# An xDeepFM kernel on one core: the rows of the field products and the dense inputs come back from DRAM as dumped halves

## The chip, the core and the metric

The kernel runs on one core of a Trainium2 chip. The metric is the device time of one execution, in microseconds (us). The core has five engines that run their own instruction streams and meet at semaphores: TensorE (PE, matmuls; its weight loads are shown as PEld), VectorE (DVE), ScalarE (ACT), GpSimd (POOL) and SyncE (SP, which here only issues DMAs), and 16 DMA engines between DRAM and the on-chip memory. PE writes its results to PSUM; all else lives in SBUF.

## What is computed

For 2048 samples with 26 categorical fields and 13 dense numbers:

```python
emb = tables[feat_idx, sparse]                    # 2048 x 26 x 32
linear_out = lin_sparse_w[feat_idx, sparse].sum(-1) + dense @ lin_dense_w
x0 = xk = emb
for w, bb in ((conv1_w, conv1_b), (conv2_w, conv2_b)):
    hp = jnp.einsum('bhd,bmd->bhmd', xk, x0).reshape(-1, h * M, E)
    xn = sigmoid(einsum('oi,bid->bod', w, hp) + bb)   # 128 maps
    xk, kept = xn[:, :64], xn[:, 64:]
cin_out = concat(kept).sum(-1) @ cin_w + cin_b
deep_x = concat([emb.reshape(-1, 26 * 32), dense])    # 845 wide
h1, h2, h3 = tanh layers of 1024, 512, 256
return linear_out + cin_out + deep_out + bias[0]
```

All is float32. The kernel gets that precision in two ways: plain f32 matmuls, which the trace shows as two passes each, and split numbers, where a value is kept as a rounded upper half and a remainder (the lower half) and each is multiplied in the faster format.

## The kernel before

**Tiles and steps.** 128 samples are a tile (16 tiles), and 8 of the 32 embedding positions are a step (4 steps in a tile, `sl` 0 to 3, 64 steps in all). `over_tiles` writes out the first tile and the last two, and loops over the 13 between.

**What a step does.** PE spreads x0's rows over 128 partitions into one of three PSUM slots `bc0` to `bc2` ("fills"); the others work from there. Three fills `K` (line 623) hold sums of field pairs: ACT squares them (line 806), PE contracts the squares with `w1s` in two halves, "first 0" and "first 1" (line 630), and ACT turns each half into `xk` and `r1` by three sigmoids (lines 810 to 812). The second layer needs 13 products of `xk` with field pairs: DVE multiplies (line 554), PE contracts each with `w2s` into `y2` (line 636, four matmul records a product), and ACT reads `y2` (line 816). Six of the 13 field pairs are spread by PE (line 616, `BY_PE`), seven by DMA: SP loads a row of `x0_rows` in DRAM 64 times over, two DMAs of 256 KB a pair (line 389).

**Where x0 comes from.** POOL gathers 26 rows of the table a tile into `emb` (line 443). ACT and POOL split `emb` into `halves` (lines 790 and 450). In each step PE turns a quarter of them (fill `T`, line 599, four matmuls) and ACT copies the result to `x0t` (line 793), which the fills of two steps later read. Once a tile, in step 2, PE also turns `emb` whole (fills `D`, line 608), ACT copies it to `deep_t` (lines 798 and 802), which holds all 2048 samples, and SP dumps it to `x0_rows` (lines 376 and 378).

**The order of a step** is a table, `STEP_WORK`: PE, ACT and the slots follow it. "of_last" are contractions of the step before's products, "of_this" those of the step's own.

```python
    ("fill", (("K", 0), ("K", 1), ("K", 2))),
    ("of_last", (9, 10, 11, 12)),
    ("fill", (("T", 0), ("D", 0), ("D", 1))),
    ("first", 0),
    ("fill", (3, 4)),
    ("of_this", (0, 1, 2)),
```

A fill takes the slots in turn, so PE waits in `slot_free` for whoever read the fill three places earlier: ACT for `K`, `T` and `D`, DVE for a product.

**After the steps** come three dense layers for four groups of 512 samples (line 750, 14 sums a group, 288 matmuls). The layer's inputs are split into `x_hi` (ACT, line 875) and `x_lo` (DVE, line 563) and so are the weights (lines 881 and 569). At the end PE adds all terms of the output in one row per group (lines 767 and 772), and ACT writes them out in four instructions (line 918).

Of the kernel before, what the change touches and what calls it, by code (L numbers as in the profile page):

```python
# [10 lines left out]
ALU = mybir.AluOpType  # L11
# [18 lines left out]
DEEP_ROWS = M * ROW + ND  # L30
LAST_E = M * ROW - (KD - 1) * P
LAST_K = LAST_E + ND
GROUPS = B // CHUNK

# [6 lines left out]
PER_GROUP = 14  # L41
PART = 16


ORDER = [3, 10, 4, 0, 7, 11, 5, 1, 8, 2, 9, 12, 6]
BY_PE = (3, 4, 7, 8, 9, 10)
# [20 lines left out]
LEFT = STEP_WORK[1][1]  # L67
SL_DEEP = 2
DEEP_PARTS = range(0, 4), range(4, KD)
SLOTS = 3  # L70
PRO_FILLS = 6
DUMPS = 2


def step_fills(sl, ahead):
# [4 lines left out]
    if ahead == 0 and sl >= STEPS - 2:  # L80
        fills = [use for use in fills if not is_t(use)]
    if ahead == 0 or sl != SL_DEEP:
        fills = [use for use in fills if not is_d(use)]
    return fills
# [4 lines left out]


def is_t(use):
    return isinstance(use, tuple) and use[0] == "T"
# [34 lines left out]
AHEAD = 6, 14, 20  # L127
assert AHEAD[-1] <= M

# [13 lines left out]
def build(nc, table, sparse, dense_t, lin_dense, pair_a, pair_b, diag_a, diag_b, w2rows, conv1_b, conv2_b,  # L143
          cin_w, scalars, W1, b1, W2, b2, W3, b3, deep_w, select, ident_f, out):
    with ExitStack() as ctx:
# [9 lines left out]
        deep_t = sb("deep_t", [P, KD, B])  # L155
# [4 lines left out]
        w_raw = [sb("w_raw0", [P, F1N // P, P])]  # L160
# [5 lines left out]
        cwd = sb("cwd", [LAST_K, 1])  # L166
# [18 lines left out]
        da = deep_t[0:M, 0:2, :].rearrange("p k b -> p (k b)")[:, 0:M * P]  # L185
        db = deep_t[0:M, 2:4, :].rearrange("p k b -> p (k b)")[:, 0:M * P]
        diag = deep_t[0:M, 4, 0:P]
# [8 lines left out]
        emb = sc("emb", [P, 2 * PER_GROUP, ROW])  # L196
        halves = sc("halves", [P, D, 2, 2, PART], F32R)
        idr = sc("idr", [P, P], F32R)
# [5 lines left out]
        xb = [sc(f"xb{i}", [P, COLS]) for i in range(len(BY_DMA))]  # L204
        x0t = [sc(f"x0t{i}", [P, CHUNK], F32R) for i in range(STEPS)]
        xk = [sc(f"xk{i}", [P, COLS]) for i in range(2)]
        r1 = sc("r1", [P, STEPS, CHUNK])
        r2 = sc("r2", [P, STEPS, CHUNK])
        cin.close()

        x_hi = sb("x_hi", [P, KD, CHUNK], F32R)
        x_lo = sb("x_lo", [P, KD, CHUNK], F32R)
        w_raw.append(sb("w_raw1", [P, F1N // P, P]))
        w_hi = [sb(f"w_hi{i}", [P, F1N // P, P], F32R) for i in range(2)]
        w_lo = [sb(f"w_lo{i}", [P, F1N // P, P], F32R) for i in range(2)]
# [9 lines left out]
        x0_rows = nc.dram_tensor("x0_rows", (TILES, M * ROW, P), F32, kind="Internal").ap()  # L225

        idx_loaded = sem("idx_loaded")
# [14 lines left out]
        sp_held = sem("sp_held")  # L242
        gathered = sem("gathered")
        high_made = sem("high_made")
        low_made = sem("low_made")
        lin_done = sem("lin_done")
        x0t_copied = sem("x0t_copied")
        deep_copied = sem("deep_copied")
        dumped = sem("dumped")
# [14 lines left out]
        x_high = sem("x_high")  # L264
        x_low = sem("x_low")
# [33 lines left out]
        GATHERED = 16 * M  # L299
        FOLDS = 2  # L300
        SUMS = STEPS - 1 + FOLDS


        def part_view(i, c):
            return halves[:, c:D:2, :, i, 0:PER_GROUP].rearrange("p (s q) g m -> p s q g m", q=Q)

        def numbers(c):
            return emb[:, :, 0:D].rearrange("p (g m) (s c q) -> p c s q g m", m=PER_GROUP, c=2, q=Q)[:, c, :, :, :, :]
# [670 lines left out]
```

## Time and profile before

| | |
|---|---|
| median of 3 runs | 1643.35 us (1642.67 to 1645.44) |
| the profiled execution, its own time | 1643.9 us |
| its span, first to last instruction | 1642.1 us |
| PE busy | 1568.1 us (95%), 6840 matmul records |
| DVE / ACT / POOL busy | 1143.1 (70%) / 704.7 (43%) / 765.0 (47%) us |
| until PE's first matmul | 49.2 us |
| dense layers, first matmul to the last sum | 1363.7 to 1631.6 us |
| DMA | 277.6 MB, 169 GB/s over the span, 192 GB/s between 73 and 1350 us |

A row of the chain of waits or of a timeline gives its start and its length in us; a row may merge several instructions (x12), and [n <-X] at its end is the idle time before it and what ended it. PE's records overlap: a matmul of 0.6 us is followed by the next after some 0.22 us, so what PE spends on a block is read from start to start.

### The profile page before, as it was taken

The page shows a single profiled execution, that of the slowest core. Times are in us where ns is not written, and L with a number is a line of the kernel's source. Part 1 is how long each engine was busy: PE and PEld are TensorE (multiplying, and loading weights), DVE is VectorE, ACT ScalarE, POOL GpSimd, SP SyncE. Part 2 cuts the span into 40 slices and gives each one's busy share as a digit, 9 for nine tenths or more (in the row PEclk, how much of TensorE's full clock was granted, in tenths as well). Part 3 has the DMA queues.
Part 4 walks back from the last instruction along what each step waited for, and adds up shares of the span by engine and source line. Part 5 has one row for each costly group of instructions (what it writes and reads, how often), then busy time and mean ns, then how long its engine had stood idle before and what let it go on. Part 6 is the DMA issues. An engine that isn't in the chain of part 4 may idle for free.

```text
span 1642.1 us, 23407 instructions
## 1 busy us (share of the span) xinstructions
PE 1568.1 (95%) x6840; PEld 681.8 (42%) x6840; DVE 1143.1 (70%) x992; ACT 704.7 (43%) x981; POOL 765.0 (47%) x631
## 2 busy tenths in 40 slices
PE   0699999999999999999999999999999997999998
PEld 0233333333333333333333333333333336787886
DVE  3187878787878787878787878787878783434432
ACT  1344444343434444444443444343444424444543
POOL 7647474757474746565655655764742010000000
PEclk9899999999999999999999999999999999999999
DMA  4588788888887888888888888888887762232231
GB/s 93 117 195 198 191 197 193 197 192 191 192 195 194 193 192 195 194 187 193 195 195 194 192 194 193 189 195 193 196 194 194 187 148 91 90 102 87 88 107 39
DMA packets 111802, 277.59 MB, mean 169 GB/s; under 512 B 26035, under 2 KB 46803, under 8 KB 111703
## 3 DMA queue, kind: packets, MB, share of 16 engines
q1 hardware_dynamic: 98456, 270.11, 65.2%
q0 software_dynamic: 13312, 7.06, 5.2%
q8 instruction: 19, 0.31, 0.1%
q14 instruction: 15, 0.12, 0.0%
HBM read 270.03 MB, written 7.04 MB: 169 GB/s over the span
## 4 chain that ended last, share of the span: by engine, by line
PE 94%; POOL 2%; DVE 1%; ACT 1%; issue 1%; DMA 0%; ACTq 0%; DVEq 0%; POOLq 0%
PE y L636 45%; PE xn L630 21%; PE bc L750 16%; PE bc L616 5%; PE bc L623 3%; PE bc L599 2%; POOL emb L443 2%; PE bc L608 1%; DVE xb L554 0%; ACT sq L806 0%; DVE hp L554 0%; DVE x_lo L563 0%; PE xn L767 0%; DMA sum<-sparse 0%; DMA emb<-table,idx_stage 0%
## 5 line engine op out<-in xcount | busy, mean ns | idle before, releaser
L554 DVE TENSOR_TENSOR hp<-bc,xk 128x1024 f32<-128x1024 f32 x384 | 448.8, 1219 | 264.7 <-PE bc L616 264.7
L554 DVE TENSOR_TENSOR xb<-xb,xk 128x1024 f32<-128x1024 f32 x448 | 581.1, 1354 | 24.7 <-ACT xk L811 24.7
L443 POOL DMA_INDIRECT emb<-table,idx_stage x416 | 495.8, 1192 | 146.2 <-issue 132.5
L636 PE MATMUL y<-xb,w2s 128*64 128x512 f32 x1792 | 423.6, 599 | 0.3 <-ACT r L816 0.3
L630 PE MATMUL xn<-sq,w1s 128*128 128x512 f32 x768 | 364.9, 612 | 5.6 <-ACT sq L806 3.4
L636 PE MATMUL y<-hp,w2s 128*64 128x512 f32 x1536 | 368.2, 600 | 0.0
L806 ACT ACTIVATE sq<-bc 128x1024 f32<-128x1024 f32 x192 | 182.8, 1027 | 261.6 <-PE bc L623 261.6
L810 ACT ACTIVATE xk<-xn,bias 64x512 f32<-64x512 f32 x128 | 87.3, 682 | 377.9 <-PE xn L630 377.9
L458 POOL TENSOR_TENSOR r<-r 128x512 f32<-128x512 f32 x96 | 148.9, 1551 | 144.4 <-ACT r L816 98.7
L630 PEld LDWEIGHTS xn<-sq,w1s 128*128 128x128 f32 x768 | 137.3, 192 | 183.9 <-issue 147.9
L636 PEld LDWEIGHTS y<-xb,w2s 128*64 128x64 f32 x1792 | 117.1, 136 | 214.3 <-issue 188.0
L450 POOL TENSOR_TENSOR halves<-emb,halves 128x448 fp32r<-128x448 f32 x32 | 58.9, 1861 | 288.6 <-ACT halves L790 288.6
L636 PEld LDWEIGHTS y<-hp,w2s 128*64 128x64 f32 x1536 | 99.0, 136 | 185.7 <-issue 172.8
L586 DVE TENSOR_TENSOR h_lo<-h_raw,h_hi 128x512 fp32r<-128x512 f32 x48 | 33.2, 692 | 142.7 <-ACT h_hi L908 142.7
L616 PEld LDWEIGHTS bc<-x0t,sel 32*128 32x128 f32 x768 | 36.7, 181 | 150.8 <-issue 57.7
L616 PE MATMUL bc<-x0t,sel 32*128 32x512 f32 x768 | 96.9, 495 | 1.0 <-DVE hp L554 1.0
L750 PE MATMUL bc<-x_hi,w_hi 128*128 128x512 f32 (+1 forms) x224 | 88.5, 395 | 8.4 <-DVE w_lo L569 8.4
L599 PE MATMUL bc<-idr,halves 128*128 128x128 f32 x256 | 43.1, 293 | 51.6 <-POOL halves L450 49.2
L906 ACT ACTIVATE h_raw<-bc,bd 128x512 f32<-128x512 f32 x48 | 33.0, 688 | 133.8 <-PE bc L750 133.8
L812 ACT ACTIVATE r<-xn,bias 64x512 f32<-64x512 f32 x128 | 87.4, 683 | 3.2
L750 PE MATMUL bc<-x_hi,w_lo 128*128 128x512 f32 (+1 forms) x224 | 88.1, 393 | 0.0
L811 ACT ACTIVATE xk<-xn,bias 64x512 f32<-64x512 f32 x128 | 87.2, 681 | 1.6
(63 smaller groups left out, 1057.7 us busy)
## 6 DMA issues: line engine op xcount, KB each, us to landing
xb<-x_rows SPq DMA_DIRECT2D x896, 256.0 KB, 4.8
w_raw<-W SPq DMA_DIRECT2D x32, 448.0 KB, 3.2
w_raw<-W SPq DMA_DIRECT2D x16, 512.0 KB, 3.2
emb<-table,idx_stage POOLq DMA_INDIRECT x416
x_rows<-deep_t SPq DMA_DIRECT2D x16, 384.0 KB
w_raw<-W SPq DMA_DIRECT2D x8, 256.0 KB, 2.6
hp<-select SPq DMA_DIRECT2D x2, 512.0 KB, 4.9
x_rows<-deep_t SPq DMA_DIRECT2D x16, 45.0 KB
```

Of the source, the lines that this page charges most:

```text
L443: nc.gpsimd.indirect_dma_start(out=emb[:, m, :], out_offset=None, in_=table, in_offset=bass.IndirectOffsetOnAxis(ap=idx_stage[:, m:m + 1], ...
L458: nc.gpsimd.tensor_tensor(r[:, 0, :], r[:, 0, :], r[:, sl, :], ALU.add).then_inc(step, 1)
L554: nc.vector.tensor_tensor(product(n)[:, :], x[:, :], xk[sl % 2][:, :], ALU.mult).then_inc(multiplied, 1)
L599: last = nc.tensor.matmul(bc[slot][:, q * P:(q + 1) * P], halves[:, d:d + 2, :, :, :].rearrange("p c g i m -> p (c g i m)"), idr[:, :], st ...
L616: last = nc.tensor.matmul(bc[slot][:, c * CHUNK:(c + 1) * CHUNK], sel[rows, ORDER[n], :], x[rows, :], start=True, stop=True)
L630: last = nc.tensor.matmul(xn[:, :], w1s[:, k, :], sq[k][:, cols], start=(k == 0), stop=(k == K1 - 1))
L636: last = nc.tensor.matmul(y2[H * c:H * c + H, :], w2s[:, ORDER[n], :], src[:, c * CHUNK:(c + 1) * CHUNK], start=(n == 0), stop=(n == PAIRS ...
L750: last = nc.tensor.matmul(bc[a % 2][:, 0:CHUNK], w[a % 2][part, k, :], x[part, at, :], start=(k == 0 and i == 0), stop=(k == rows - 1 and ...
L806: nc.scalar.activation(sq[k][:, :], bc[slot][:, :], ACT.Square).then_inc(squared, 1)
L810: nc.scalar.activation(xk[slot][0:H, cols], xn[0:H, :], ACT.Sigmoid, bias=bias1[0:H, :])
L811: nc.scalar.activation(xk[slot][H:P, cols], xn[0:H, :], ACT.Sigmoid, bias=bias1[0:H, :]).then_inc(xk_made, 1)
L812: nc.scalar.activation(r1[H * c:H * c + H, sl, :], xn[H:P, :], ACT.Sigmoid, bias=bias1[H:P, :]).then_inc(xn_read, 1)
```

## The change

- **x0's rows by DMA.** The fills `T`, `halves` and the split by POOL go. `deep_t` shrinks to one tile; of each `D` fill ACT makes two copies, `deep_t` (full) and `deep_halves` (rounded), and DVE subtracts them for the lower half. SP dumps `deep_t` as before and both halves to a new DRAM tensor, `x0_halves`. In each step ACT issues four DMAs, `load_rows`, that bring x0t's rows of two steps ahead (26 rows of 2 KB each). The fields are grouped by 16, not 14, and the products' order (`ORDER`, `BY_PE`) follows.
- **The step's table.** `D` is in step 1 and in three fills; fills 3 and 4 stand ahead of "first 0"; five contractions stand in "of_last" and five in the last block.
- **Dense layers.** `x_hi` and `x_lo` have their own memory and are loaded from `x0_halves` and `dense_halves` in 16 DMAs a group: for group 0 in step 2 of the last tile, for the others in the second layer of the group before. The first weights are split at the start.
- **Start.** Tile 0's indices are wrapped first, tile 0 is turned in three parts as its fields land, and its rows go through the same dump and reload.
- **End.** The terms of the dense numbers, of the linear part and of `sum1` are added in the last step; one ACT instruction writes the output row.

```diff
-PER_GROUP = 14
-ORDER = [3, 10, 4, 0, 7, 11, 5, 1, 8, 2, 9, 12, 6]
-BY_PE = (3, 4, 7, 8, 9, 10)
+PER_GROUP = 16
+ORDER = [0, 1, 2, 3, 8, 4, 5, 9, 6, 7, 10, 11, 12]
+BY_PE = (3, 4, 6, 7, 9, 10)
...
-    ("of_last", (9, 10, 11, 12)),
-    ("fill", (("T", 0), ("D", 0), ("D", 1))),
+    ("of_last", (8, 9, 10, 11, 12)),
+    ("fill", (("D", 0), ("D", 1), ("D", 2))),
+    ("fill", (3, 4)),
     ("first", 0),
-    ("fill", (3, 4)),
     ("of_this", (0, 1, 2)),
+    ("fill", (6, 7)),
     ("first", 1),
-    ("fill", (7, 8)),
-    ("of_this", (3, 4)),
     ("fill", (9, 10)),
-    ("of_this", (5, 6, 7, 8)),
+    ("of_this", (3, 4, 5, 6, 7)),
...
-SL_DEEP = 2
-DEEP_PARTS = range(0, 4), range(4, KD)
+SL_DEEP = 1
+DEEP_PARTS = range(0, 3), range(3, KD - 1), range(KD - 1, KD)
...
+        def load_rows(eng, t, sl, c):
+            first = sl * STEP_D + c * Q
+            for half in range(2):
+                rows = x0_halves[bass.ds(t, 1), half, :, :].rearrange("t (m e) b -> (t m) e b", e=ROW)
+                start = H * c + half
+                eng.dma_start(x0t[sl][start:start + 2 * M:2, :].bitcast(F32),
+                              rows[:, first:first + Q, :].rearrange("m d b -> m (d b)")).then_inc(x0_loaded[sl % 2], 16)
...
+            def turned_deep(slot, part):
+                ks = DEEP_PARTS[part]
+                rows = rows_of(ks)
+                src = bc[slot][rows, 0:len(ks) * P].rearrange("p (k b) -> p k b", b=P)
+                nc.scalar.activation(deep_t[rows, ks[0]:ks[-1] + 1, :], src, ACT.Copy).then_inc(deep_copied, 1)
+                nc.scalar.activation(deep_halves[rows, 0, ks[0]:ks[-1] + 1, :], src, ACT.Copy).then_inc(deep_rounded, 1)
...
+                            if what == 0 and (sl < 2 or ahead > 0):
+                                if sl == SL_DEEP + 1:
+                                    act.wait_ge(halves_dumped, t * (16 * HALF_DUMPS) + 16 * HALF_DUMPS)
+                                    act.sem_inc(act_held, 1)
+                                for c in range(2):
+                                    load_rows(act, t + (sl + 2) // STEPS, (sl + 2) % STEPS, c)
                             act.wait_ge(k_contracted, k_contracted_by(s, what))
...
                         spread_by_dma(t, sl, i)
+                        if i == 2 and sl == SL_DEEP + 1 and ahead > 0:
+                            dump_halves(t + 1)
+                    if sl == SL_DEEP and ahead > 0:
+                        dump(t + 1)
+                    if sl == 2 and ahead == 0:
+                        sp.wait_ge(dense_dumped, 64)
+                        load_x(0, 0, 1)
...
                         nc.vector.tensor_tensor(product(n)[:, :], x[:, :], xk[sl % 2][:, :], ALU.mult).then_inc(multiplied, 1)
-                        if n == 8 and sl == 1 and ahead > 0:
+                        if n == 3 and sl == SL_DEEP and ahead > 0:
+                            dve.wait_ge(gathered, t * GATHERED + GATHERED)
                             sum_linear(t + 1)
+                        if n == 7 and sl == SL_DEEP and ahead > 0:
+                            dve.wait_ge(deep_rounded, t * DEEP_N + 2 * DEEP_N)
+                            for ks in DEEP_PARTS:
+                                lower_deep(ks)
```

PE's row in the first tile where `emb` is turned, before (`y` is the contraction of products, `xn` that of squares, `bc<-x0t,sel` a pair's fill; the first row is of_last):

```order
L636 MATMUL y<-xb,w2s 64x512 x4
L599 MATMUL bc<-idr,halves 128x128 x4
L608 MATMUL bc<-idf,emb 128x128 x6
L608 MATMUL bc<-idf,emb 90x128
L630 MATMUL xn<-sq,w1s 128x512 x3
L616 MATMUL bc<-x0t,sel 128x512 x4
```

The same place now:

```order
L725 MATMUL y<-xb,w2s 64x512 x4
L697 MATMUL bc<-idf,emb 128x128 x6
L697 MATMUL bc<-idf,emb 90x128
L705 MATMUL bc<-x0t,sel 128x512 x4
L719 MATMUL xn<-sq,w1s 128x512 x3
L725 MATMUL y<-xb,w2s 64x512 x6
```

The turning of x0 (`halves`) is gone, and the fills of pairs 3 and 4 moved from behind the contraction of the squares to right behind the turning of `emb`.

ACT's row at that place before, from the squares of step 2 on:

```order
L806 ACTIVATE sq<-bc 128x1024 x3
L816 ACTIVATE r<-y,bias 128x512
L793 ACTIVATE x0t<-bc 128x512
L798 ACTIVATE deep_t<-bc 128x4x128
L798 ACTIVATE deep_t<-bc 128x2x128
L802 ACTIVATE deep_t<-bc 90x128
L810 ACTIVATE xk<-xn,bias 64x512
```

And now, behind the read of `y` in step 1:

```order
L892 ACTIVATE deep_t<-bc 128x384
L893 ACTIVATE deep_halves<-bc 128x384
L892 ACTIVATE deep_t<-bc 128x384
L893 ACTIVATE deep_halves<-bc 128x384
L892 ACTIVATE deep_t<-bc 90x128
L893 ACTIVATE deep_halves<-bc 90x128
L364 DMA x0t<-x_halves 26x512 x4
L900 ACTIVATE xk<-xn,bias 64x512
```

One copy went (x0t), three came (the rounded ones), and four DMAs stand between the copies and the reading of `xn`; those four stand at that place in every step.

## Rows read from the trace of the kernel before

**Rows 1.** The page: shares of the chain that ended last, by engine.

```profile
PE 94%; POOL 2%; DVE 1%; ACT 1%; issue 1%; DMA 0%; ACTq 0%; DVEq 0%; POOLq 0%
```

**Rows 2.** Window of all steps: length, busy time of each engine, clock, DMA share, GB/s.

```profile
73.00:1350.00 1277.00, 1275.67 (x5549) 453.36 (x5551) 1012.55 (x842) 552.63 (x764) 714.22 (x577) 1.00 0.82 192
```

**Rows 3.** Chain of waits through a step that turns emb: start, length, who, records.

```profile
355.76 0.59 PE bc L599 x4
356.35 0.79 PE bc L608 x7
...
359.72 0.43 PE bc L616 x3
...
366.08 1.87 PE y L636 x8
...
368.39 3.58 PE y L636 x16
```

**Rows 4.** Chain of waits, the last tile: squares' contraction with and without T ahead.

```profile
1303.12 2.62 PE xn L630 x6
...
1322.48 2.77 PE xn L630 x6
```

**Rows 5.** Timeline of ACT in the step of rows 3.

```profile
355.81 0.69 ACT L816 ACTIVATE r<-y,bias 128x512 f32<-128x512 f32 x1 [1.20 <-PE y L636]
356.39 0.60 ACT L793 ACTIVATE x0t<-bc 128x512 fp32r<-128x512 f32 x1
356.95 0.87 ACT L798 ACTIVATE deep_t<-bc 128x512 f32 x2
357.70 0.27 ACT L802 ACTIVATE deep_t<-bc 90x128 f32 x1
```

**Rows 6.** Timeline of SP at the start: the first 14 loads of xb.

```profile
57.04 8.85 SPq L389 DMA_DIRECT2D xb<-x_rows  x14
```

**Rows 7.** Windows: one with the dump of emb, one without (columns as rows 2).

```profile
358.00:361.40 3.40, 3.40 (x15) 1.09 (x15) 2.64 (x2) 1.52 (x3) 2.58 (x3) 1.00 1.00 242
371.00:391.00 20.00, 20.00 (x90) 7.04 (x88) 15.05 (x14) 8.13 (x11) 16.42 (x14) 1.00 0.82 193
```

**Rows 8.** DMA issues: count, size of one, median us from issue to landing.

```profile
xb<-x_rows SPq DMA_DIRECT2D x896, 256.0 KB, 4.8
```

**Rows 9.** Chain of waits at the start.

```profile
7.59 1.13 POOL emb L443
...
15.26 3.28 POOL emb L443
...
44.44 1.90 ACT halves L790 x2
...
53.70 2.75 ACT sq L806 x3
...
72.86 4.54 PE xn L630 x6
...
89.65 0.89 PE bc L623 x6
```

**Rows 10.** Timeline of ACT and POOL behind the last step.

```profile
1355.43 0.69 ACT L816 ACTIVATE r<-y,bias 128x512 f32<-128x512 f32 x1 [13.76 <-PE y L636]
...
1358.87 0.78 POOL L463 TENSOR_TENSOR sum<-r 128x128 f32<-128x128 f32 x1
```

**Rows 11.** Chain of waits: the bulk of the first and of the second group's dense sums.

```profile
1363.71 62.04 PE bc L750 x264
...
1432.15 60.30 PE bc L750 x264
```

**Rows 12.** Timeline of the end.

```profile
1631.61 1.90 PE L767 MATMUL xn<-sum,cw 128*1 128x512 f32 x16
...
1635.90 1.06 PE L772 MATMUL xn<-idf,lin_sum 128*1 128x128 f32 x32
...
1637.08 2.79 ACT L918 ACTIVATE orow<-xn,bias_out 1x512 f32<-1x512 f32 x4 [4.68 <-PE xn L772]
```

More of the change, by code:

```diff
@@ L72 @@
 DUMPS = 2
+HALF_DUMPS = 3
 def step_fills(sl, ahead):
@@ L123 @@
 assert TILE_FILLS % SLOTS == 0 and PRO_FILLS % SLOTS == 0
-AHEAD = 6, 14, 20
+AHEAD = 8, 16, 23
 assert AHEAD[-1] <= M
+ROW_LOADS = 4
+FIRST_FIELDS = range(0, 12), range(12, 24), range(24, M)
+assert all((ks[-1] + 1) * P <= (fields[-1] + 1) * ROW for ks, fields in zip(DEEP_PARTS, FIRST_FIELDS[:-1]))
 def feature_pairs():
@@ L159, in build @@
         idf = sb("idf", [P, P])
-        w_raw = [sb("w_raw0", [P, F1N // P, P])]
+        w_raw = [sb(f"w_raw{i}", [P, F1N // P, P]) for i in range(2)]
         bd1 = sb("bd1", [P, F1N // P])
@@ L195, in build @@
         idx_stage = sc("idx_stage", [P, M], I32)
[L196 to L198 removed]
+        emb = sc("emb", [P, M, ROW])
+        deep_t = sc("deep_t", [P, KD, P])
+        deep_halves = sc("deep_halves", [P, 2, KD, P], F32R)
         sel = sc("sel", [P, NU, P], F32R)
@@ L299, in build @@
         GATHERED = 16 * M
+        DEEP_N = len(DEEP_PARTS)
         FOLDS = 2
         SUMS = STEPS - 1 + FOLDS
[L304 to L308, printed above, removed]
         def over_tiles(eng, tile):
@@ L324, in over_groups, with rows_of @@
             group(GROUPS - 1, False, True)
-        X_AFTER = {F1N // P + i: range(2 * i, min(2 * i + 2, KD)) for i in range(-(-KD // 2))}
+        def rows_of(ks):
+            return slice(0, LAST_E if ks[-1] == KD - 1 else P)
         def x_tile(k):
@@ new lines, in dump_first @@
+            def dump_first(part):
+                sp.wait_ge(deep_lowered, part + 1)
+                hold()
+                k, k_end = DEEP_PARTS[part][0], DEEP_PARTS[part][-1] + 1
+                if k_end < KD:
+                    for i in range(2):
+                        sp.dma_start(x0_halves[0, i, k * P:k_end * P, :].rearrange("(k p) b -> p k b", p=P),
+                                     deep_halves[:, i, k:k_end, :].bitcast(F32)).then_inc(first_halves, 16)
+                    sp.dma_start(x0_rows[0, k * P:k_end * P, :].rearrange("(k p) b -> p k b", p=P),
+                                 deep_t[:, k:k_end, :]).then_inc(first_rows, 16)
+                else:
+                    sp.dma_start(x0_halves[0, :, k * P:M * ROW, :].rearrange("i p b -> p i b"),
+                                 deep_halves[0:LAST_E, :, k, :].bitcast(F32)).then_inc(first_halves, 16)
+                    sp.dma_start(x0_rows[0, k * P:M * ROW, :], deep_t[0:LAST_E, k, :]).then_inc(first_rows, 16)
@@ new lines, in load_x @@
+            def load_x(g, part, parts):
+                loads = []
+                for i, x in enumerate((x_hi, x_lo)):
+                    for k in range(KD):
+                        rows = P if k < KD - 1 else LAST_E
+                        src = x0_halves[bass.ds(g * (CHUNK // P), CHUNK // P), i, k * P:k * P + rows, :]
+                        loads.append((x[0:rows, k, :].bitcast(F32).rearrange("p (t b) -> p t b", b=P),
+                                      src.rearrange("t p b -> p t b")))
+                    loads.append((x[LAST_E:LAST_K, KD - 1, :].bitcast(F32), dense_halves[i, :, bass.ds(g * CHUNK, CHUNK)]))
+                for dst, src in loads[part * X_LOADS // parts:(part + 1) * X_LOADS // parts]:
+                    sp.dma_start(dst, src).then_inc(x_loaded, 16)
@@ L393, in tile @@
                     s = t * STEPS + sl
-                    if sl == SL_DEEP + 1 and ahead > 0:
-                        dump(t + 1)
                     for i, n in enumerate(BY_DMA):
@@ L594, in _ @@
         def _(pe):
-            def turn_x0(slot, sl):
-                for q in range(Q):
-                    d = sl * STEP_D + 2 * q
-                    last = nc.tensor.matmul(bc[slot][:, q * P:(q + 1) * P],
-                                            halves[:, d:d + 2, :, :, :].rearrange("p c g i m -> p (c g i m)"),
-                                            idr[:, :], start=True, stop=True)
-                last.then_inc(filled, 1)
             def turn_deep(slot, ks):
-                rows = emb[:, 0:M, :].rearrange("p m e -> p (m e)")
+                rows = emb[:, :, :].rearrange("p m e -> p (m e)")
                 for at, k in enumerate(ks):
```

421 lines of the change are left out of this document (220 added, 201 removed).

## The prediction, made before the changed kernel ran

> **What bounds the kernel now.** I read the chain of waits first: 94% of it is PE [rows 1]. The window over all steps says that it is PE's own work and no wait: 1275.7 of 1277 us busy, at the full clock, while DVE is at 79%, ACT at 43% and DMA at 0.82 [rows 2]. So in the steps only what PE executes, and new waits of PE, change the time. Outside them PE waits in three places: 49 us at the start for the gathers and for what is made of them [rows 9], 8.4 us between the steps and the dense layers [rows 10, 11], and some 5 us at the end, when ACT writes the output [rows 12]. A step takes 20.0 us, a tile 80.6 us (three steps, and one that also turns emb in 0.79 us [rows 3]).
>
> **The change, part by part.** Sums are made against the profiled execution's own time, 1643.9 us; the median of the runs is 0.5 us lower.
>
> **Fill T goes.** PE spends 0.59 us on it [rows 3]. The contraction of the squares right behind it takes 2.62 us, and 2.77 us where no T is ahead of it [rows 4], so T costs 0.59 + 2.62 - 2.77 = 0.44 us. Of the 62 in the steps the one in step 0 lies under a wait; 61 x 0.44 = 26.8 us less. ACT's copy of 0.60 us and POOL's and ACT's splits go too, on engines with room: nothing.
>
> **One block of contractions fewer.** 8 contraction records take 1.87 us and 16 take 3.58 us [rows 3]: 0.214 us each and 0.16 us a block. A step had four blocks (16, 12, 8, 16 records) and will have three (20, 12, 20). 62 steps x 0.16 = 9.9 us less.
>
> **The wait behind the turning of emb.** Before, the contraction of the squares (2.6 us) stood between fills D and the fills of pairs 3 and 4, and hid ACT's copies. Now pairs 3 and 4 come right behind D and take the slots of D0 and D1, so PE waits until ACT has made both copies of both. ACT must first read y2, which it can begin 0.05 us after the last contraction; 0.58 us later it starts the next instruction [rows 5]. Two copies of 768 columns together took 0.87 us, the next starting after 0.75 us [rows 5]; two copies of 384 columns are 768 too. So D1's rounded copy is done 0.05 + 0.58 + 0.75 + 0.87 = 2.25 us behind the contractions. PE needs 0.79 us for the turning [rows 3] and waits 1.5 us. 15 tiles turn emb so: 15 x 1.5 = 22.5 us more. With no overlap between ACT's instructions it is 2.43 - 0.79 = 1.65 us and a hand-over; if ACT read y2 only later in its pipeline or the copies overlapped more, 1.2 us: 18 to 30 us in all. This is the term that eats most of the gain.
>
> **Row loads on ACT.** Four DMAs in each step, between y2's read and the reading of xn. No DMA of ACT is in the trace; SP's 14 took 8.85 us, 0.63 us each [rows 6]. After the contractions of "of_last", PE needs a pair of fills 0.43, squares 2.77, 12 records 2.73, fills 0.44: it wants xn free 6.4 us later. ACT needs 0.63 (y2), 4c and three reads of xn, 2.1 us (at y2's 0.69 each [rows 5]). With c = 0.63 us it is done at 5.2 us, or, as the reads must wait for the squares at 3.2 us, at 5.3: hidden. The cover is gone at c = 0.9 us. In the step that turns emb ACT is 1.9 us later, but so is PE. The loads land some 12 us before the K fills that read them; a load of 256 KB lands in 4.8 us [rows 8], these are 52 KB. Taken at nothing.
>
> **Dumps and DMA.** A tile moves 192 GB/s x 80.6 us = 15.5 MB [rows 2]; the dump of the halves adds 0.86 MB and the row loads 0.83 MB. At the 242 GB/s that a full stretch shows [rows 7], 17.2 MB take 71 us of an 80 us tile: room is left. SP issues the dump in step 2 after DVE's subtraction behind product 7 of step 1; I place that at some 18 us into step 1, the landing at 23 to 24, and ACT's wait for it at 28. PE's turning needs the gathers 25 us into the tile; POOL, at 714 of 1277 us [rows 2], has less to do than before. DVE gets three subtractions in step 1 (some 1.4 us) on top of 16 us in a step of 21.6: product 10 must be done before fill K2 of the next step, and I find it 1 us ahead. Nothing, up to 1 us a tile.
>
> **Start.** emb was complete at 44.4 us and the squares began at 53.7 [rows 9]. The first gather can start some 3 us earlier, as one tile's indices are loaded and wrapped and not sixteen, and one gather took 3.3 us in place of 1 beside work of DVE that goes [rows 9]. Behind the last field's landing now stand: a turning, two copies of 0.27 us [rows 5], a subtraction, a dump of some 2.8 us, a reload of some 3 us, 8 us in all in place of 9.3. Squares 5.5 us earlier, and step 0 (16.8 us to the next K fills [rows 9]) has its fills of pairs 3 and 4 under a wait: 6 us less (3 to 8).
>
> **Last step.** The 16 loads of x, 3.4 MB in pieces of 512 B, are issued by SP in step 2 of the last tile, ahead of xb's loads for step 3. At 242 GB/s [rows 7] they hold the queue for 14 us. SP's queue is free of step 2's own loads about 9 us into that step, so the next step's first pair lands at some 26 to 27 us, where DVE is ready for it at 20.5 by my count, and the two others behind it. DVE has some slack until fills 3 and 4, so it is 3 to 6 us late, and it sets that step's end: 5 us more. The moved terms (row of sum1 0.9, dense 0.9, linear 1.0 us) delay its fills by 2 us: 2 more.
>
> **Into the dense layers.** PE stopped at 1355.3, just ahead of ACT's read of y2, and began at 1363.7 [rows 10, 11], and its first 264 records took 62.04 us where the next group's took 60.30 [rows 11]: 8.4 + 1.7 us. Now the first sum's operands lie ready, and it runs at once (21 records of 0.23 us, 4.8 us). The second needs its weights split, into memory that the steps used: behind POOL's last addition at 1359.65 [rows 10], some 2.2 us on ACT and DVE (an estimate from their speed: 896 columns each at the pace of rows 5 and a little more). It starts at 1361.9, where it started at 1370.1: 8.2 us less. The loads of x for the next group share the queue with the weights; 4.3 MB in 28 us is close to what it carries: 1 us more (0 to 8).
>
> **End.** Three terms go from the end, half of 1.9, 0.9 and 1.0 us, and three of four output instructions (2.79 to 0.69 us) [rows 12]: 4.8 us less.
>
> Sum: -26.8 - 9.9 + 22.5 - 6 + 5 + 2 - 8.2 + 1 - 4.8 = -25.2 us: **1618.7 us**, or 1618 beside the median; I give 1619.
>
> **The rivals.**
>
> A. *The copies are covered.* If PE's wait behind the turning is 0.3 us and not 1.5, 18 us more are won: 1601. Against it: the slots' order makes PE wait for D1's rounding, and no row shows ACT copying faster. Chance 0.1.
>
> B. *ACT's DMAs cost more than SP's, and the change is slower.* From c = 0.9 us on, each of the 46 steps without the turning that issue loads (62, less 15 and the first) loses 4c - 3.6 us, since PE finds xn unread. At c = 1.04 us the whole gain of 25 us is gone, and beyond it the kernel is slower; at 1.13 us, what POOL's first gather took to issue [rows 9], 46 x 0.9 = 42 us: 1661. For it: ACT's are a third engine's, not seen. Against it: they are SP's kind. Chance 0.12.
>
> C. *Small pieces are slow.* The loads of x read 512 B at a time. The stretch with the dump in it, 858 pieces of 512 B, moved 242 GB/s at a share of 1.00, the same per share as 193 at 0.82 [rows 7], but these were written to DRAM. If pieces read from DRAM take double, 14 us become 28: the last step waits 14 us more, and in each of the three other groups x comes some 5 us late: 1619 + 29 = 1648. Chance 0.08. The Trainium skill (Perfetto Trace Analysis, DMA Optimizations) has the rule for this: transfers under 2 KB carry a heavy overhead each. By it C would be the case; the trace does not agree for writes of 512 B, and no row here reads such pieces.
>
> D. *Late by a chain.* DVE's subtractions, or the dump that ACT waits for in step 2, come 1 to 1.5 us too late in each tile: 15 to 22 us, 1634 to 1641. For it: the margins, 1 us at fill K2 and some 4 us at ACT's wait, are my own counting over two steps. Chance 0.15.
>
> **How the numbers follow.** My own case, 0.55, holds 1606 to 1630: the wait at 1.2 to 2.0 us (-4.5, +7.5), last step and dense layers 3 less to 7 more, start 2 less to 3 more. With A and most of D the range is 1600 to 1640; B and C are mostly left out. A measurement here can tell about 0.2%, 3.3 us, from no change. Faster by more: my case, A, most of D and the mild part of B: 0.80. Within: the upper end of D, a part of B and of C, 0.07. Slower: B and C, 0.13.
>
> **What would show it.** In the changed kernel's chain of waits: PE rows of a step that sum to 19.4 us with three blocks of y; a wait of PE for deep_halves of 1.5 us, 15 times; ACT's four DMAs within 2.5 us and no PE wait for r in the other steps; the xb products of the last step waiting for a DMA by some 5 us; dense sums from right behind the last contraction, with a gap of some 2 us behind the first sum. I am wrong if a step without the turning is not 0.6 us shorter, or if PE waits for anything else once a step.

## The result, and where the time went

| | before | changed |
|---|---|---|
| median of 8 runs each, us | 1644.61 (1642.67 to 1645.95) | 1633.59 (1631.63 to 1636.30) |
| ratio to before, 95% interval | | 0.9934 (0.9923 to 0.9945) |
| span of the profiled execution, us | 1642.1 | 1630.5 |

The kernel became 11.0 us faster; 25 us were forecast. The page of the changed kernel: the chain by engine, and the landing of xb.

```profile
PE 91%; ACT 2%; POOL 2%; issue 1%; SPq 1%; DMA 1%; ACTq 1%; DVE 1%; POOLq 0%; DVEq 0%
...
xb<-x_rows SPq DMA_DIRECT2D x896, 256.0 KB, 6.8
```

PE had 94% of the chain before [rows 1] and has 91% now. SPq and ACTq (SP and ACT issuing DMAs) and DMA have 1% each where they had none or 0%, and ACT has 2% where it had 1%: these are the new waits. A load of xb lands 6.8 us after its issue, 4.8 before [rows 8].

The steps are numbered 0 to 63, and PE makes the K fills once in each, so they serve as marks by which the two executions can be laid side by side (us):

| stretch | before | changed | difference | forecast |
|---|---|---|---|---|
| start of the span to the K fills of step 1 | 89.6 | 84.9 | -4.7 | -6 |
| from there to the K fills of step 62 (61 steps) | 1228.3 | 1217.3 | -11.0 | -14 |
| from there to the last contraction of y | 37.4 | 51.6 | +14.2 | +7 |
| from there to the end of the dense sums | 276.3 | 270.9 | -5.4 | -7 |
| the terms of the output, and the end | 10.5 | 5.7 | -4.8 | -5 |

**The steps.** The chain of waits of the changed kernel, from the K fills of a step that turns emb to the next ones (start, length, who, records):

```profile
404.40 0.90 PE bc L712 x4
405.30 4.44 PE y L725 x20
409.75 0.49 PE bc L697 x3
...
411.67 0.39 ACT deep_halves L893
...
412.11 0.50 PE bc L705 x2
412.61 2.77 PE xn L719 x6
415.38 2.73 PE y L725 x12
...
421.76 4.44 PE y L725 x20
426.20 0.90 PE bc L712 x6
```

The T fill of [rows 3] is gone, y stands in three blocks, and the step takes 426.20 - 404.40 = 21.80 us. Steps without a turning take 19.34 to 19.37, where they took 19.95. Behind the turning PE stands while ACT copies: D1's rounded copy ends at 412.06. The list of waits has PE's idle time there (us in total, times, longest):

```profile
PE bc L705 <- ACT deep_halves L893: 21.8, 15, 1.5
```

ACT in an ordinary step (timeline: start, length, then the idle time before it):

```profile
371.07 0.69 ACT L906 ACTIVATE r<-y,bias 128x512 f32<-128x512 f32 x1 [2.06 <-PE y L725]
371.20 3.57 ACTq L364 DMA_DIRECT2D x0t<-x_halves  x4
375.05 0.68 ACT L900 ACTIVATE xk<-xn,bias 64x512 f32<-64x512 f32 x1 [3.29 <-PE xn L719]
```

Four issues take 3.57 us, 0.89 each. They begin while the read of y2 still runs. The squares' contraction ended at 374.23; ACT begins to read xn 0.8 us after that, is done at 377.13, and PE wants xn free at 377.39. The row loads are hidden by 0.26 us.

**The last two steps.** The chain there:

```profile
1309.33 0.59 SPq L459
...
1321.70 0.61 SPq L459
...
1325.50 9.05 DMA xb<-x_rows
...
1341.28 7.15 PE y L725 x20
...
1349.40 4.47 PE y L725 x20
```

and the windows (length, busy time of PE, PEld, DVE, ACT, POOL, then clock, DMA share, GB/s):

```profile
1305.00:1325.00 20.00, 20.00 (x88) 6.78 (x86) 14.01 (x12) 5.43 (x8) 5.46 (x4) 1.00 1.05 253
1325.00:1335.00 10.00, 7.31 (x58) 1.73 (x54) 2.88 (x3) 0.69 (x1) 1.27 (x1) 0.73 1.06 241
1329.70:1346.60 16.90, 12.77 (x34) 3.21 (x36) 13.94 (x13) 0.00 (x0) 0.00 (x0) 0.50 0.77 184
```

SP issues the 16 loads of x in 13 us, the DMA engines are full, and xb of the last step lands late. PE waits for DVE, and for 16.9 us its granted clock is 0.50, the lower of its two levels (1.2 of 2.4 GHz): a block of 20 records takes 7.15 us where 20 take 4.44.

**The start.** The chain again: the first gather, the last field landing, the dump, the reload, the squares, the K fills.

```profile
4.46 1.10 POOL emb L534
...
35.06 3.06 DMA emb<-table,idx_stage
...
42.23 2.35 DMA x_halves<-deep_halves
44.67 1.62 ACTq L364
...
49.55 2.86 ACT sq L896 x3
...
84.92 0.89 PE bc L712 x6
```

**The dense layers.** Their second sum and the second group, in the chain:

```profile
1359.70 4.44 PE bc L854 x18
...
1422.38 61.32 PE bc L854 x264
```

The second sum starts at 1359.70, 5.8 us behind the last contraction (1353.87). But 264 records take 61.32 us where they took 60.30 [rows 11].

### The profile page after: what moved, and what is told of

It reads as the page before. It is cut to its first block, busy times and chain, and to the rows that moved or that the text cites. A ratio compares the mean times of both kernels' runs of the same rounds, so it can differ in the third digit from the quotient of the medians.

```text
span 1630.5 us, 23599 instructions
## 1 busy us (share of the span) xinstructions
PE 1543.6 (95%) x6584; PEld 657.9 (40%) x6584; DVE 1107.8 (68%) x1017; ACT 641.8 (39%) x904; POOL 796.0 (49%) x600
## 4 chain that ended last, share of the span: by engine, by line
PE 91%; ACT 2%; POOL 2%; issue 1%; SPq 1%; DMA 1%; ACTq 1%; DVE 1%; POOLq 0%; DVEq 0%
PE y L725 45%; PE xn L719 22%; PE bc L854 15%; PE bc L705 5%; PE bc L712 3%; POOL emb L534 1%; SPq L459 1%; ACT deep_halves L893 1%; ACTq L364 1%; DMA xb<-x_rows 1%; PE bc L697 0%; SPq L465 0%; ACT sq L896 0%; ACT deep_t L892 0%; PE xn L777 0%
## 5 line engine op out<-in xcount | busy, mean ns | idle before, releaser
L534 POOL DMA_INDIRECT emb<-table,idx_stage x416 | 601.7, 1446 | 146.6 <-issue 130.4
L666 DVE TENSOR_TENSOR xb<-xb,xk 128x1024 f32<-128x1024 f32 x448 | 551.1, 1275 | 32.9 <-ACT xk L901 22.5
L725 PE MATMUL y<-xb,w2s 128*64 128x512 f32 x1792 | 438.4, 604 | 3.5 <-DVE xb L666 3.5
L719 PE MATMUL xn<-sq,w1s 128*128 128x512 f32 x768 | 369.6, 618 | 4.4 <-ACT sq L896 2.2
L900 ACT ACTIVATE xk<-xn,bias 64x512 f32<-64x512 f32 x128 | 87.3, 682 | 421.0 <-PE xn L719 373.6
L545 POOL TENSOR_TENSOR r<-r 128x512 f32<-128x512 f32 x96 | 123.5, 1293 | 243.8 <-ACT r L902 157.6
L725 PEld LDWEIGHTS y<-hp,w2s 128*64 128x64 f32 x1536 | 104.9, 137 | 200.1 <-issue 165.4
L906 ACT ACTIVATE r<-y,bias 128x512 f32<-128x512 f32 x64 | 44.0, 687 | 160.6 <-PE y L725 160.6
L854 PE MATMUL bc<-x_lo,w_hi 128*128 128x512 f32 (+1 forms) x224 | 88.2, 394 | 0.0
```

What stands on the lines that cost most here:

```text
L534: nc.gpsimd.indirect_dma_start(out=emb[:, m, :], out_offset=None, in_=table, in_offset=bass.IndirectOffsetOnAxis(ap=idx_stage[:, m:m + 1], ...
L545: nc.gpsimd.tensor_tensor(total, r[:, 0, :] if sl == 1 else total, r[:, sl, :], ALU.add).then_inc(step, 1)
L666: nc.vector.tensor_tensor(product(n)[:, :], x[:, :], xk[sl % 2][:, :], ALU.mult).then_inc(multiplied, 1)
L719: last = nc.tensor.matmul(xn[:, :], w1s[:, k, :], sq[k][:, cols], start=(k == 0), stop=(k == K1 - 1))
L725: last = nc.tensor.matmul(y2[H * c:H * c + H, :], w2s[:, ORDER[n], :], src[:, c * CHUNK:(c + 1) * CHUNK], start=(n == 0), stop=(n == PAIRS ...
L854: last = nc.tensor.matmul(bc[a % 2][:, 0:CHUNK], w[a % 2][part, k, :], x[part, at, :], start=(k == 0 and i == 0), stop=(k == rows - 1 and ...
```

## The experiments

"Before" ran beside each group of them, at 1644.3 to 1645.4 us; ratios are to it.

| run | what differs from the changed kernel | us | ratio (95%) |
|---|---|---|---|
| e1 | squares' contraction behind the turning | 1610.93 | 0.9798 (0.9780 to 0.9815) |
| e2 | x loads four a step in tile 14 | 1624.08 | 0.9877 (0.9860 to 0.9893) |
| e3 | e1 and e2 | 1604.02 | 0.9759 (0.9741 to 0.9778) |
| e4 | four blocks of y again | 1639.25 | 0.9965 (0.9953 to 0.9978) |
| e5 | ACT's row loads in halves | 1911.94 | 1.1626 (1.1605 to 1.1647) |
| e6 | e3, row loads on SP | 1601.32 | 0.9743 (0.9728 to 0.9758) |
| e7 | e3, output terms behind the first dense sum | 1603.60 | 0.9752 (0.9738 to 0.9765) |
| e8 | second weight pair 68 KB higher | 1633.94 | 0.9932 (0.9917 to 0.9947) |
| e9 | x loads last in SP's queue | 1626.97 | 0.9892 (0.9877 to 0.9908) |
| e10 | x loads issued by POOL | 1630.42 | 0.9912 (0.9897 to 0.9927) |
| e11 | e3, e6 and e7, 32 bytes of padding | 1597.68 | 0.9721 (0.9707 to 0.9734) |
| e12 | 96 bytes of padding | 1626.93 | 0.9892 (0.9876 to 0.9907) |
| e13 | e11 with 96 bytes | 1593.39 | 0.9695 (0.9682 to 0.9708) |

### e1: the cover put back

```diff
     ("fill", (("D", 0), ("D", 1), ("D", 2))),
-    ("fill", (3, 4)),
     ("first", 0),
+    ("fill", (3, 4)),
     ("of_this", (0, 1, 2)),
```

> The changed kernel with the contraction of the squares put back between the turning of emb and the fills of pairs 3 and 4; nothing else. My theory (PE waits there for ACT's copies, 1.66 us in each of 15 tiles): the step that turns emb goes from 21.80 to about 20.15 us, the others stay at 19.36, and the time falls by 25 us, to about 1609. Rival (DVE needs pairs 3 and 4 early, and the new place saved it a wait): steps grow, since the products of 3 and 4 start 2.8 us later; PE waits for DVE's products in each step and the time falls by less than 10 us or rises.

Measured: 22.7 us less than the changed kernel. The turning step, in the chain:

```profile
406.13 0.92 PE bc L697 x7
407.05 2.58 PE xn L719 x6
```

No wait behind the turning; those steps take 20.07 to 20.48 us, 20.23 on the mean, in place of 21.80: 15 x 1.57 = 23.6 us. Three other steps are some 0.5 us longer, so the 61 steps take 22.4 us less. The start was 2.4 us later in this profiled execution (K fills of step 1 at 87.3), as it was in several of the runs, with the landing of the gathers. The wait term is shown, in place and in size.

### e2, e3: the x loads moved away

```diff
-                    if sl == 2 and ahead == 0:
-                        sp.wait_ge(dense_dumped, 64)
-                        load_x(0, 0, 1)
+                    if ahead == 1:
+                        if sl == 0:
+                            sp.wait_ge(dense_dumped, 64)
+                        load_x(0, sl, 4)
```

> The changed kernel, but the 16 loads of x for the first dense group are issued four a step over the four steps of the tile before the last, in place of all in step 2 of the last tile. My theory (they hold SP and the DMA queue ahead of the last step's xb loads): the last two steps, 51.6 us now, take about 40, and the time falls by 11 to 12 us, to about 1622; DVE's 9 us wait for xb goes. Rival (the last step is long because of the three terms that were moved into it and DVE's own chain): 51.6 us fall to 49 at best, and the time by under 3 us. A third way: four loads a step delay xb in the tile before, and what is won is given back there.

> Both edits, the contraction between and the early loads of x. If the two causes are apart: the sum of the two gains, about 1597 us. If the shorter tile leaves DMA no room (its share is 0.9 already in the changed kernel), xb's loads become the bound and 5 to 10 us of the sum are missing.

Measured: e2 is 9.5 us faster than the changed kernel. The stretch from the K fills of step 62 to the last contraction takes 41.3 us in place of 51.6, and the tile before pays 0.4 us. So x's loads cost 10.3 us where they stood. e3 has nearly both gains: 29.6 us, where the two measured singly add up to 32.2 and I expected 37. Its start was 2.5 us later than the changed kernel's, and some steps take 19.8 to 20.5 us. The rival for such a loss, a DMA queue without room, is not what makes them: e6 moves the same bytes and nearly all of them vanish.

### e4: the fourth block

```diff
     ("first", 1),
+    ("of_this", (3, 4)),
     ("fill", (9, 10)),
-    ("of_this", (3, 4, 5, 6, 7)),
+    ("of_this", (5, 6, 7)),
```

> The changed kernel with the last block of contractions cut in two again: products 3 and 4, then the fills of 9 and 10, then 5, 6 and 7. Four blocks a step as in the kernel before. My theory (each block costs 0.16 us beside its records): a step takes 19.52 in place of 19.36 us and the time rises by 10 us, to about 1644. Rival (a block costs nothing, and what a step won beyond the 0.44 us of fill T came from elsewhere): no change, 1634.

A piece of its chain, the last two blocks of a step:

```profile
384.64 1.87 PE y L726 x8
...
386.95 2.73 PE y L726 x12
```

1.87 + 2.73 = 4.60 us in place of 4.44 for the 20 in a row. A step is 0.15 us longer (19.51, 21.94), as forecast: 9.1 us in the 61 steps. Only 5.7 us show in the median, as the last two steps take 3.4 us less (48.2). That is not the block's doing: DVE's last product comes no earlier there, but PE's granted clock is low for 10.2 us and not for 17.

### e5, e6: what ACT's issues cost

e5 issues each row load as two of 13 rows, e6 moves all to SP.

```diff
-                start = H * c + half
-                eng.dma_start(x0t[sl][start:start + 2 * M:2, :].bitcast(F32),
+                for m in (0, M // 2):
+                    start = H * c + half + 2 * m
+                    eng.dma_start(x0t[sl][start:start + M:2, :].bitcast(F32),
```

> The changed kernel, but each of ACT's four row loads a step is issued as two DMAs of 13 rows in place of one of 26; the same bytes and the same pieces. In the changed kernel ACT's four take 3.57 us a step (0.89 us each), and they end just in time for the reading of xn. If an issue costs ACT's instruction stream a fixed time per DMA, ACT is 3.5 us late in each step: 46 to 61 steps x 3.5 = 161 to 214 us more, 1795 to 1848 us, and PE waits for r (the read of xn) once a step. If the cost goes by rows or bytes, eight halves take as long as four wholes and the time stays at 1634. If ACT's sequencer runs far enough ahead that issues don't hold up the reading of xn at all, it also stays, though the profile shows 7 us of issues.

> The version of e3 (squares' contraction behind the turning, x loads early), but SP issues all row loads, behind the last xb load of a step, and ACT none. If the row loads on ACT cost nothing because they are hidden, the time stays at that of e3, 1604 (1602 to 1607), steps of 19.35 and 20.16 us. If ACT's issues still cost PE something here and there (e3 has a step of 19.8 to 19.9 every 16 or so, and some turning steps of 20.3 to 20.5 in place of 20.16), those go: 1601 to 1602. If SP's own queue is what the kernel hangs on (14 loads of 0.6 us and now 4 more, 11 us of a 19.4 us step), xb lands late and DVE is late: 1610 or more.

e5 came out 278 us above the changed kernel, and beyond the 214 that I had given as the most. Its ACT timeline in one step:

```profile
434.66 7.27 ACTq L365 DMA_DIRECT2D x0t<-x_halves  x8
```

its chain there:

```profile
440.41 0.48 PE bc L706 x4
...
444.36 5.49 PE xn L720 x6
```

and a window with that wait in it (columns as above):

```profile
442.00:450.00 8.00, 5.64 (x10) 2.08 (x10) 2.46 (x3) 2.17 (x4) 6.32 (x6) 0.60 0.92 185
```

A DMA of 13 rows costs ACT 0.91 us, one of 26 rows 0.89: the price is per DMA. PE waits 3.4 us (440.89 to 444.31), about what the forecast says, 3.7 more issuing less the 0.26 of slack. The rest is the clock. In the window with the wait the granted clock is 0.60, mostly the lower level, and the six records that take 2.77 us elsewhere take 5.49. Over the 61 steps PE is idle 167 us longer than in the changed kernel, within the 161 to 214 that I gave; its clock is low for 232 us, which at half speed costs up to 116. The two make up the 278. A step takes 24.5 us on the mean, not 20.0. The Trainium skill (TensorE: Matmul & The Clock Gate, Part 1) says that the clock halves when the engine has been idle; the trace agrees here. Not every wait has that price: the fifteen of 1.45 us in the changed kernel's steps left the granted clock at 1.00 (window 100 to 1300).

In e6, SP's row for the same four loads:

```profile
367.80 3.73 SPq L364 DMA_DIRECT2D x0t<-x_halves  x4
```

0.93 us each: ACT is not a dearer place to issue, this kind of DMA costs more than one of xb (0.63 us, [rows 6]). With ACT free the turning steps take 20.07 us each and the scattered longer ones nearly vanish; the 61 steps take 4.5 us less than in e3, the median is 2.7 lower. The last two steps take 1.7 us more: before its last fills PE waits 1.64 us in both kernels, but only in e6 did the clock go down behind it, for 3.4 us.

### e7: the terms out of the last step

```diff
-                            if final:
-                                ...
-                                add_term(cwd[:, :], dense_rows, start=True)
-                                add_linear()
...
+                    if is_first and a == 0:
+                        ...
+                        add_term(cwd[:, :], dense_rows, start=True)
+                        add_linear()
+                        add_term(cw1[:, :], sum1)
```

> The version of e3, but the three terms of the output that the change moved into the last step (dense numbers 0.96 us, linear part 0.98, sum1 0.97) stand behind the first dense sum, where PE waits 0.86 us for the second weights. The last step loses 2.9 us if all three are on the path there (the first two stand ahead of the fills of pairs 3 and 4, for which DVE waits, the third between two blocks of y with nothing to wait for), the dense part gains 2.9 - 0.86 = 2.0: 0.9 us less in all, 1603. From the K fills of step 62 to the last y: 38.4 us in place of 41.3. If the last step is bound by DVE alone, the terms there were free, that stretch stays at 41.3 less 0.97, and the time is 1605.

```profile
1311.53 8.73 PE y L726 x40
1320.26 5.00 PE bc L847 x21
1325.26 0.96 PE xn L778 x8
1326.22 0.98 PE xn L786 x32
1327.21 0.86 PE xn L778 x8
```

The stretch is 38.36 us (1281.90 to 1320.26) as expected, 2.8 less than in e3: all three terms lay on the path of the last step. From the K fills of step 62 to the end of the span e7 takes 317.3 us and e3 318.1. The medians, 0.4 us apart, can't show a gain of that size; the traces do.

### e9, e10: queue or bandwidth

e9 issues the x loads of group 0 in step 3 (`sl == 3`), behind the last xb; e10 has POOL issue them, behind its second `add_up` of r2 in the last tile:

```diff
+                if ahead == 0:
+                    ...
+                    load_x(pool, 0, 0, 1, x_first)
                 add_up(t, 3, r1, r1_step, xn_read, 2, sum1)
```

> The changed kernel, but SP issues the 16 x loads of group 0 one step later, behind the last xb load of the whole program. In the changed kernel the last two steps take 51.6 us, in e2 (x loads spread over the tile before) 41.3, which costs one us elsewhere. Theory: xb of the last step comes late because the x loads stand ahead of it, in SP's queue (13 us of issuing) and in the DMA engines (3.7 MB, 15 us at 242 GB/s). Then here nothing delays xb: 41.3 us again. The x loads are issued from some 1318 on, in 10 to 13 us, and land at 1335 to 1340 at 242 GB/s; the first dense sum begins at some 1343.5, so they are just in time: 1623 to 1624. If they land later than that, each us late is a us more. If the order in the queue were not the matter, the time would stay at 1634.

> The changed kernel, but POOL issues the 16 x loads of group 0, at the same time as SP did (the beginning of step 62), and SP none, so that SP's queue is free for xb while the bytes still compete. If SP's issuing (13 us in which no xb load starts) is what makes xb late, the last two steps fall from 51.6 to 41.3 us: 1623. If it is the bandwidth (3.7 MB of x beside 3.7 MB of xb a step, at some 240 GB/s), xb is as late as before, and the time stays at 1634. Between the two: the x loads take 15 us of the DMA engines, the steps leave 18% of them free, so with both streams at once xb is late by 15 less some 6 us, and the last two steps take 46 to 48 us: 1628 to 1630.

e10, POOL's timeline (the first seven of its 16 issues), the chain, and the window of the low clock:

```profile
1310.11 5.31 POOL L378 DMA_DIRECT2D x_hi<-x_halves  x7
```

```profile
1321.00 13.73 DMA xb<-x_rows
...
1338.06 5.56 PE y L728 x20
```

```profile
1336.90:1340.20 3.30, 2.94 (x10) 1.09 (x12) 2.63 (x4) 0.00 (x0) 0.00 (x0) 0.50 1.04 247
```

e9, SP's timeline, the chain, and a window:

```profile
1327.23 7.03 SPq L459 DMA_DIRECT2D x_hi<-x_halves  x7
```

```profile
1340.94 4.87 DMA x_lo<-dense_halves
...
1345.94 24.27 PE bc L854 x97
```

```profile
1335.00:1341.00 6.00, 6.00 (x34) 1.68 (x32) 4.39 (x4) 0.00 (x0) 0.00 (x0) 1.00 1.20 274
```

DVE's last products in the changed kernel, in e10 and in e2 (timelines):

```profile
1344.78 2.35 DVE L666 TENSOR_TENSOR xb<-xb,xk 128x1024 f32<-128x1024 f32 x2
```

```profile
1345.34 1.23 DVE L669 TENSOR_TENSOR xb<-xb,xk 128x1024 f32<-128x1024 f32 x1 [0.63 <-DMA xb<-x_rows]
```

```profile
1339.48 2.35 DVE L667 TENSOR_TENSOR xb<-xb,xk 128x1024 f32<-128x1024 f32 x2
```

With SP's queue free but the same bytes moving (e10), the stretch is 1302.74 to 1349.06, 46.3 us: of the 10.3 half comes back (5.2; the medians show 3.2), half stays (5.1). That is the middle case that I had written for e10, but not for its reason. Counted from the K fills of step 62 (1302.25, 1302.67 and 1304.27), DVE is done with its last product at 44.9 us in the changed kernel, at 43.9 in e10 and at 37.6 in e2. So with SP free the first three products of the last step come 5 us earlier, but the later ones wait for bandwidth (an xb took 13.7 us to land), and in the end 1.0 us is won. The rest of the 5.2 is the clock: in e10 PE waits about as long in all, but mostly in one piece of 4.50 us, the clock is low for 3.4 us and not for 17, and the last contraction ends 2.5 us behind DVE's last product, not 6.7. Bandwidth is thus the larger part of the delay. Whether SP's own time or the place behind x in its queue held up the first products, e10 can't tell apart.

With the loads behind the last xb (e9), nothing delays xb (41.2 us), but the last x lands 2.8 us after PE wants it.

### e8, e11, e12, e13: where the buffers lie

e8 moves w_hi1 and w_lo1 behind h3. The others put one tensor ahead of the steps' buffers:

```diff
+        pad = sb("pad", [P, 24])
         cin = ExitStack()
```

(8 columns in e11, 24 in e12 and e13).

> The changed kernel, with the second pair of split weights (w_hi1, w_lo1) put behind h3 in SBUF and not ahead of h_raw and h_hi, 65 KB higher. In the changed kernel the matmuls of the dense sums follow each other after 0.2286 us where they use the first pair and after 0.2343 us where they use the second, against 0.2276 us in the kernel before; 1 us a group. If where the buffers lie sets this, the odd sums change, at best to 0.228: 264 matmuls of a group in 60.3 us in place of 61.3, 4 us less, 1630. If it is the parity itself (the PSUM bank, or what ACT and DVE do beside an odd sum) nothing changes: 1634, 0.2286 and 0.2343.

> e3 (squares' contraction behind the turning, x loads early) with e6 (row loads on SP) and e7 (terms of the output behind the first dense sum) together, and 32 bytes of padding in SBUF ahead of all buffers of the steps and of the second pair of weights, which puts them on multiples of 64 bytes (they lie at 32 more now; in the kernel before all weights, x and h lie at 32 more; in the changed one the first pair and x at 0, the second pair and h at 32). e6's gain over e3 (2.7 us, part of it in the start) and e7's 0.9 add up: 1600. If the alignment is what spaces the matmuls of the odd sums at 0.2343 us, a group's 264 matmuls go from 61.3 to 60.3 us and the time is 1596; if not, 61.3 stays.

> The changed kernel with nothing but 96 bytes of padding in SBUF ahead of the buffers of the steps and of the second pair of weights. By each sum's spacing so far: where weights and the moving operand start at the same place modulo 128 bytes the matmuls follow each other after 0.227 to 0.229 us (kernel before, all at 32: 0.2276 and 0.2267; changed kernel, first pair and x at 0: 0.2286, second pair and h at 32: 0.2271; e11, 0 and 0: 0.2276, 64 and 64: 0.2279); where they differ, after 0.2305 (64 and 0) to 0.2346 (0 and 32). The padding puts all of them at 0 modulo 128. If that is the rule, every sum goes to 0.227 to 0.229, the 264 matmuls of a group take 60.3 us in place of 61.3, and the time is 4 us less than the changed kernel's 1633.6: 1629.6. If the rule is another (modulo 64, or the distance between buffers), some sums stay at 0.2305 to 0.2346 and the gain is 0 to 2 us.

> e11 with 96 bytes of padding in place of 32, so that the second pair of weights and h lie at 0 modulo 128 as the first pair and x do. If equal places modulo 128 are the rule, 264 matmuls of a group go from e11's 60.93 us to 60.3, 2.5 us less in all: 1595. If not, the time is e11's, 1597.7. The steps are as in e11: 19.35 and 20.07 us.

A group's 264 records in e8, in e11 and in e12 (one row each, from three kernels' chains):

```profile
1424.51 61.34 PE bc L854 x264
```

```profile
1387.30 60.96 PE bc L856 x264
```

```profile
1421.24 60.30 PE bc L855 x264
```

Spacing of the matmuls in one group, start to start, mean of a sum, with the buffers' start addresses modulo 128 bytes from the compiled kernels (layers 1 and 2, without the first sum of the group, which has waits in it; where there are two numbers, the first is layer 1):

| | weights, operand | us |
|---|---|---|
| before | 32, 32 | 0.2276 and 0.2267 |
| changed, layer 1, even and odd sums | 0, 0 and 32, 0 | 0.2284 and 0.2344 |
| changed, layer 2, even and odd sums | 0, 32 and 32, 32 | 0.2344 and 0.2274 |
| e8, layer 1, odd sums | 32, 0 | 0.2344 |
| e11, layer 1, even and odd sums | 0, 0 and 64, 0 | 0.2277 and 0.2305 |
| e11, layer 2, even and odd sums | 0, 64 and 64, 64 | 0.2334 and 0.2280 |
| e12 | 0, 0 | 0.2276 and 0.2267 |

Wherever the two sides differ the matmuls are spaced wider, by 0.0029 us or more against the kernel before; wherever they agree it is 0.0013 us at most, and the one number that e12 changes puts the 264-record rows back to 60.30. e8 fits: its move, 69632 bytes, is 544 times 128. All these addresses fit a rule modulo 256 or 512 as well, and no run here tells these apart. e12's dense sums take 266.9 us in place of 271.0, the 4.1 us expected; its median fell by 6.7. Of the rest the traces show 1.8 us in the last two steps (49.8 and 51.6 us), where the clock was low for 13.7 us and not for 17. e13 is 4.3 us below e11, 2.5 expected: its dense sums take 2.6 us less, and the start was 1.8 us earlier in its profiled execution. It is the fastest version: 3.05% (2.92 to 3.18) below the kernel before, 40 us below the changed one.

## Why the prediction was right and wrong

**Right: what bounds the steps, fill T, and the block.** A step without a turning became 0.60 us shorter, the forecast 0.44 + 0.16. e4 gave the block by itself, 0.15 us.

**Right place, size a tenth short: the wait behind the turning.** The turning steps grew by 1.1 us (20.69 to 21.80) where the others lost 0.60: 1.7 us for the wait, 15 times, 25.6 us in place of 22.5; the bound for copies without overlap was 1.65. The four copies of D0 and D1 took 1.64 us together, where the forecast had 1.62. What it had short were small things around them: the next instruction 0.63 us behind the start of y2's read, not 0.58, 0.05 us from the last copy to PE, and 0.06 us more for the fill behind it.

**Wrong: the term of the last step, +5 for the x loads and +2 for the terms.** It measured 14.2, and the 7.2 us between are more than half of the miss of 13.5 us. The x loads cost 10.3 (e2) in place of 5. The first xb of the last step landed where I had it: DVE begins on it 26.9 us behind the K fills of step 62. But the third product could begin only 5.4 us after the first and was 9.0 us late, DVE's slack gave back no more than 1.7, and so the last product is 7.3 us late (44.9 and 37.6 in e2), not 3 to 6. The other 3.0 us had no term in the sum at all: PE, once waiting, runs on at a lower clock (7.15 us for a block of 4.44) and ends 6.7 us behind DVE's last product, where it is 3.7 in e2. I also left out the 13 us in which SP issues no xb; in e10 that turned out to delay the last product by 1.0 us only. The moved terms cost 2.8, not 2 (e7): I had the first two on the path and not the third. The remaining 1.1 us has no run of its own; behind the last fills now stand 40 contraction records, where there were 32.

**Start: -4.7 for -6.** The first gather was 3.1 us earlier, as forecast. Behind the landing stood 11.4 us (38.1 to 49.55) and not 8: the reload that I put at 3 us took 4.9, since ACT's four issues alone take 3.9 (the last ends at 48.7), and the dump took 4.0 with its three issues and not 2.8. In the experiments' profiled executions, all with the same start, the K fills of step 1 stand at 84.5 to 87.6 us, so this term is known to some 2 us.

**Into dense: -5.4 for -7.2.** The sums run from right behind the last contraction and the second waits for its weights, as forecast; it came 9.2 us nearer to the last contraction, not 8.2, and the 1 us for x's loads did not show. The 4.1 us that the buffers' places cost (e12) were not in my sum; without them the term would have been -9.5.

**End: -4.8, as forecast**, though the parts named there add up to 4.95.

None of these errors cancelled another stage's: each stage gained what the forecast said or less. Only within the dense layers did two errors partly cancel.

**Rival A** (copies covered) did not occur; e1 shows that another order of the table gives just that, and 1611 us. **Rival B** (ACT's issues too dear) missed by little: c is 0.89 us and its threshold was 0.9. e5 shows what lies behind the threshold, and that its price, which I took as the delay alone, is 1.7 times that (278 us for 167 us of waiting). **Rival C** (512-byte pieces read slowly) is ruled out: with x's loads in flight the engines moved 253 GB/s at a share of 1.05 (changed kernel), and 274 at 1.20 where x's pieces were all that moved (e9). That is 241 and 228 for a share of 1, against the 242 of [rows 7]: 6% less at most, not half. The Trainium skill (DMA: Bandwidth & Descriptors, Specifications) puts the least transfer at line rate at 512 B; these windows agree with it. They don't agree with the rule of the Trainium skill that the prediction named (Perfetto Trace Analysis, DMA Optimizations), if it is read for pieces as the prediction did; it is stated for small DMAs, and these are 512-byte pieces of DMAs of 256 KB. **Rival D** (DVE or the dump late in each tile) did not occur: the 46 ordinary steps are 19.35 us almost without exception.

## What to carry to other kernels

A burst of prefetches that stands ahead of the loads that the next step waits for costs bandwidth, the time of the queue that issues it, and then PE's clock in the waits that it makes. Spread it over steps with room; that was worth 9.5 us here, and putting the contraction back as cover for ACT's copies 22.7. When an engine's slack is a few tenths of a microsecond, count its DMA issues as instructions. Look at the granted clock behind a new wait of PE before you price it: in e5 waits of 2.7 us on the mean cost 1.7 times their length, in the changed kernel's steps waits of 1.45 us cost 1.6 us each. After buffers are moved, look at the spacing of one unchanged matmul: where it has grown, compare the addresses.

## What was not expected of the hardware

- Matmuls whose weights and moving operand start at different places modulo 128 bytes were spaced 0.2305 to 0.2347 us, others 0.2267 to 0.2285 (the rounded format of the split numbers, 512 columns); 96 bytes of padding gave 4.1 us back. Why it is so no run shows, nor whether 128 bytes is the period or 256 or 512.
- A DMA of 26 rows of 2 KB costs its issuer 0.89 us on ACT and 0.93 us on SP, and one of 13 rows, half the bytes, 0.91 us on ACT.
- A wait of PE of 3.4 us made the block behind it 2.7 us longer (e5). The same wait of 1.64 us was followed by 3.4 us at the lower clock in e6 and by none in e3.
